# ScalarE's queries and keys ahead of the exponential, two buffers of shifted scores, and an earlier output in the sampling stage

## What was changed

In attention, `shifted` gets two buffers, chosen by the parity of the batch. GpSimd's subtraction therefore waits for the exponential of two batches before, not of the batch before. In each odd batch ScalarE evacuates the queries and keys first and takes the exponential of the previous batch behind them. In the sampling stage VectorE writes the last chunk's output of the previous image, and completes that image's statistics, behind the third product of the first chunk instead of at the chunk's end.

```diff
--- before.py
+++ after.py
@@ -68,7 +68,7 @@
 
         score = sb("score", [P, 2, 32, TOK])
         smax = sb("smax", [P, 2, 32])
-        shifted = sb("shifted", [P, 32, TOK])
+        shifted = sb("shifted", [P, 2, 32, TOK])
         prob = sb("prob", [P, 4, 32, 64])
         rsum = sb("rsum", [P, 2, 32])
         pT = sb("pT", [P, 4, 4, 2, TOK])
@@ -382,7 +382,7 @@
 
             def exps(m, n):
                 act.wait_ge(s_sub, BATCHES * m + n + 1)
-                act.activation(prob[:, n % 4, :, 0:TOK], shifted[:], ACT.Exp).then_inc(s_exp, 1)
+                act.activation(prob[:, n % 4, :, 0:TOK], shifted[:, n % 2], ACT.Exp).then_inc(s_exp, 1)
 
             def turned(v, m, a):
                 for w in range(4):
@@ -413,10 +413,10 @@
                     a = attended(n, first)
                     if a is not None:
                         turned(v, m, a)
+                    if n % 2 == 1 and n < BATCHES and not (last and n == BATCHES - 1):
+                        qk_evac(v, m, n // 2 + 1)
                     if n <= BATCHES and not (first and n == 0):
                         exps(m, n - 1)
-                    if n % 2 == 1 and n < BATCHES and not (last and n == BATCHES - 1):
-                        qk_evac(v, m, n // 2 + 1)
                     if a is not None:
                         attend_evac(v, m, a)
                     if n % 2 == 1 and n < BATCHES:
@@ -450,9 +450,9 @@
                     if n < BATCHES:
                         pool.wait_ge(s_max, BATCHES * m + n + 1)
 
-                        if not (first and n == 0):
-                            pool.wait_ge(s_exp, BATCHES * m + n)
-                        nc.gpsimd.tensor_tensor(shifted[:], score[:, n % 2], smax[:, n % 2].unsqueeze(2).to_broadcast([P, 32, TOK]),
+                        if not (first and n < 2):
+                            pool.wait_ge(s_exp, BATCHES * m + n - 1)
+                        nc.gpsimd.tensor_tensor(shifted[:, n % 2], score[:, n % 2], smax[:, n % 2].unsqueeze(2).to_broadcast([P, 32, TOK]),
                                                 ALU.subtract).then_inc(s_sub, 1)
                     if n <= BATCHES and not (first and n == 0):
                         pool.wait_ge(s_sum, BATCHES * m + n)
@@ -1208,6 +1208,9 @@
                         if c == 2:
                             reaches(m, p)
                         products(m, p, c, 2)
+                        if c == 0 and not start:
+                            output(m - 1, 1 - p, 3, None)
+                            complete(m - 1, 1 - p)
                         if c == 1:
                             farthest(m, p)
                         if c == CH - 1 and not (last and p == 1):
@@ -1218,9 +1221,6 @@
                         weigh(CH * m, c, 1)
                         if c > 0:
                             output(m, p, c - 1, stored(i, p, first))
-                        elif not start:
-                            output(m - 1, 1 - p, 3, None)
-                            complete(m - 1, 1 - p)
 
             pairs(dve, body)
             weigh(CH * (B - 1), 3, 2)
```

## The computation

```python
# shifted window attention: 7x7 windows (49 tokens), 8 heads of 8 channels
attn = einsum('whnd,whmd->whnm', q * hd ** -0.5, k) + rpb + mask
attn = softmax(attn, axis=-1)
x = einsum('whnm,whmd->whnd', attn, v) @ proj_weight.T + proj_bias
...
# deformable sampling: a 3x3 convolution gives two offsets per pixel and channel
coords = clip(offsets + grid)
mapped = bilinear(x, coords)      # four neighbours of each pixel
```

## The kernel as it stood

| what | value |
|---|---|
| time, median of 2 runs | 6887.76 us (6881.88 to 6893.65) |
| the profiled execution, time and span | 6905.38 us, 6903.6 us |
| PE busy | 5670.0 us (82%) |
| DVE busy | 5010.6 us (73%) |
| ACT busy | 3546.3 us (51%) |
| POOL busy | 2702.1 us (39%) |
| 600 to 1400 us (attention): PE, DVE, ACT, POOL busy | 672.70, 670.09, 589.10, 556.72 us |
| 2200 to 4660 us (sampling): PE, DVE, ACT, POOL busy | 2155.49, 1843.35, 1451.33, 463.69 us |

### Its profile

One profiled execution on the slowest core, in us unless ns is written; L12 is line 12 of the kernel. 1 busy time (PEld: TensorE's weight loads), 2 busy tenths in 40 slices (PEclk: granted clock), 3 DMA queues, 4 the chain that ended last, 5 costly groups with the idle time before them and its releaser, 6 DMA issues. The chain is left out here.

```text
span 6903.6 us, 240594 instructions
## 1 busy us (share of the span) xinstructions
PE 5670.0 (82%) x103779; PEld 3877.9 (56%) x103779; DVE 5010.6 (73%) x8502; ACT 3546.3 (51%) x5176; POOL 2702.1 (39%) x1572
## 2 busy tenths in 40 slices
PE   6888888888886888888888888887899968676666
PEld 4666666666664666666666666663555546333332
DVE  7888888888884777777777777788222245888887
ACT  5777777777775556655555566553323223111111
POOL 5766766676773111211121112110000000677777
PEclk9999999999998999999999999998999989666666
DMA  1101011011102232233223322327455455454544
GB/s 34 32 22 32 23 32 32 22 32 28 25 23 46 49 63 51 51 67 60 51 51 65 61 51 51 65 42 166 96 112 111 107 159 203 108 134 124 136 124 97
DMA packets 380025, 490.28 MB, mean 71 GB/s; under 512 B 295648, under 2 KB 331744, under 8 KB 360544
## 3 DMA queue, kind: packets, MB, share of 16 engines
q1 hardware_dynamic: 353376, 449.37, 28.0%
q0 software_dynamic: 25600, 25.74, 1.7%
HBM read 342.80 MB, written 132.11 MB: 69 GB/s over the span
## 5 line engine op out<-in xcount | busy, mean ns | idle before, releaser
L1890 POOL DMA_INDIRECT qu_code<-in_emb_t,qu_index x800 | 754.2, 943 | 1524.8 <-DVE qu_index L2016 1340.1
L781 PE MATMUL df_ps<-df_xc,df_wc 64*64 64x392 f32 x9216 | 915.7, 525 | 228.4 <-ACT df_u L928 145.8
L1095 DVE TENSOR_TENSOR df_terms<-df_dxy,df_wt 128x1568 f32<-128x1568 f32 x512 | 1059.0, 2078 | 3.6
L455 POOL TENSOR_TENSOR at_shifted<-at_score,at_smax 128x1568 f32<-128x1568 f32 x256 | 722.1, 2821 | 627.9 <-DVE at_smax L533 625.0
L1001 POOL TENSOR_TENSOR df_dy<-df_xd 128x600 f32<-128x600 f32 x64 | 177.3, 2770 | 1983.8 <-PE df_ps L811 1944.0
L300 PE MATMUL at_psR<-at_ident,at_prob 128*128 128x128 f32 x4096 | 583.2, 291 | 251.4 <-POOL at_prob L460 144.1
L781 PEld LDWEIGHTS df_ps<-df_xc,df_wc 64*64 64x64 f32 x9216 | 422.3, 142 | 629.0 <-issue 491.3
L460 POOL TENSOR_TENSOR at_prob<-at_prob,at_rsum 128x1568 f32<-128x1568 f32 x256 | 732.7, 2862 | 1.1 <-DVE at_rsum L541 1.1
L300 PEld LDWEIGHTS at_psR<-at_ident,at_prob 128*128 128x128 f32 x4096 | 473.2, 148 | 323.7 <-ACT at_on L397 125.1
L912 ACT ACTIVATE df_u<-df_ps,df_bc 64x84 f32<-64x84 f32 (+3 forms) x768 | 259.2, 337 | 759.4 <-PE df_ps L781 598.6
L810 PE MATMUL df_ps<-df_terms,df_minus 64*64 64x196 f32 x5120 | 582.8, 332 | 80.4 <-DVE df_rows L1104 49.9
(11 more groups left out here) (259 smaller groups left out, 13064.3 us busy)
## 6 DMA issues: line engine op xcount, KB each, us to landing
qu_z<-z SPq DMA_DIRECT2D x64, 1568.0 KB, 6.6
df_ahead<-x SPq DMA_DIRECT2D x64, 826.0 KB, 16.2
df_raw<-x SPq DMA_DIRECT2D x64, 826.0 KB, 11.3
br_x<-x SPq DMA_DIRECT2D x128, 392.0 KB, 5.5
z<-br_z SPq DMA_DIRECT2D x256, 196.0 KB
x<-at_frame SPq DMA_DIRECT2D x16, 1740.5 KB
at_xtok<-in_x SPq DMA_DIRECT2D x32, 784.0 KB, 8.4
x<-df_x2o SPq DMA_DIRECT2D x64, 392.0 KB, 4.0
```

The costliest lines, as they stand in the source:

```text
L455: nc.gpsimd.tensor_tensor(shifted[:], score[:, n % 2], smax[:, n % 2].unsqueeze(2).to_broadcast([P, 32, TOK]), ALU.subtract).then_inc(s_su ...
L781: mm = pe.matmul(ps[out, k, 0:LC], wc[half, 3 * row + x, out], xc[half, y:y + RC, x:x + W], start=start, stop=stop)
L1095: dve.tensor_tensor(terms[:, (5 * c + j) % 4].rearrange("p t (y x) -> p t y x", x=W), taps, wt[:, c % 2, 1].rearrange("p t (y x) -> p t y ...
L1890: pool.indirect_dma_start(out=code[0:rows, p, n, :], out_offset=None, in_=A["emb_t"], in_offset=bass.IndirectOffsetOnAxis(ap=index[0:rows, ...
```

## Timing with the edit

Change in run time: +1.2%.

The change makes the kernel slower: 6972.62 us median of 2 runs (6970.52 to 6974.72) against 6887.76 us before, a ratio of 1.0123 (95% interval 1.0101 to 1.0145). The profiled execution after has a span of 6968.7 us against 6903.6 us, a difference of 65.1 us where the medians differ by 84.9 us; single executions of the kernel before lay between 6881 and 6926 us over all runs. I therefore take shares of the time from the traces and totals from the timed runs.

The account below looks back on a forecast made before the run. The prediction saw VectorE almost back to back in attention, with the change acting on the two engines feeding it. It added 100 us for attention to 6888 and took off 30 for sampling: about 6955 us, range 6840 to 7035 us.

Parts of the forecast that it names:

- The copies cannot start before TensorE has made their product: Attention, ScalarE: copies moved ahead wait for TensorE's products of queries and keys, about 3.1 us in a pair of batches.
- The row sum starts late: Attention, VectorE: exponential behind both copies, row sum some 0.7 us later, value copy and transposes about 1.4 us later.
- the sampling term: Sampling stage: earlier output and completion let TensorE's convolution start about 1.4 us sooner; priced 1 us an image, 30 us.
- The way named for ending on the other side: Attention slack absorbs the later exponential entirely, convolution recovers 3 of 4.9 us per image: about 6800 us; faster by over 2%: 0.06.

## Review

### Why the prediction was right in direction, and where its sizes were off

The prediction was 6955 us, in a range from 6840 to 7035 us; the kernel took 6972.62 us.

**The main cause.** The new order on ScalarE makes the kernel slower by itself: with only the order changed, one buffer of shifted scores and the sampling stage as before, the kernel took 7000.12 us against 6898.47 us; with order and second buffer 6995.91 us, a ratio of 1.0142 (1.0121 to 1.0163). Before the change ScalarE took the exponential of the last batch while TensorE was still at the scores and at the product that the copies need. With the copies first ScalarE stands idle until that product is there: its waits for the product grew by 356.4 us over the stage, from 33.9 to 390.3 us, while its waits for GpSimd's difference, which the exponential reads, fell by 260.0 us, from 279.5 to 19.5 us. Then 3 us of copies stand before the exponential, and VectorE's row sum waits for it: 0.5 us before, 117.5 us after. The whole change costs 84.9 us.

**The copies cannot start before TensorE has made their product.** This step held. The prediction put the wait at about 3.1 us in each pair of batches; the trace after has 2.67 us in the pair at 1042 us and 390.3 us over 127 waits, 3.1 us on average. In that pair ScalarE stood idle until 1042.54 us, although the exponential's input was done at 1041.74 us, and took the exponential only at 1045.46 us, right behind the copy of the keys. The Trainium skill ("PSUM — Partial Sum Buffer", section "Engine vs sequencer instructions") says that the queues of ScalarE, VectorE and GpSimd are strictly first in, first out, and that TensorE's matmuls start and complete in program order. By that rule the exponential cannot slip into the wait once its input is ready, and the trace agrees.

**The row sum starts late.** The step said that it starts some 0.7 us later in a pair, that transposes and a copy behind it move back by about 1.4 us, and that the even batch absorbs a part. VectorE's new wait is 117.5 us over 89 waits, 1.3 us each and 0.9 us for each of 128 pairs, while its wait for scores shrank by 29.4 us; TensorE's transposes wait 102.2 us for a copy behind the exponential, and did not before. The prediction priced attention at 0.8 us a pair, 100 us; the attention half alone measured 97.4 us, with an interval from 83 to 112 us. The mechanism was right, but the 0.8 us were chosen between delays of 0.7 and 1.4 us and not worked out, so that the sum came within 3 us is in part luck.

**How the loss divides.** With ScalarE made to wait for the product but the exponential still ahead of the copies, attention's last maximum came 43.8 us later than before, against 91.4 us with the attention half of the change, and the kernel took 6950.24 us against 6902.31 us (a ratio of 1.0058 against 1.0142). With TensorE's product made ahead of the scores, attention ended 54.1 us sooner than in the attention half of the change and VectorE's wait for the exponential fell to 0.5 us. So two fifths to half of the loss came with the wait while the exponential stayed in front, and over half went when the product came early. Neither is a pure price: the first kernel also delays the copies, the second the scores. How the loss divides between the idle wait and the exponential behind late copies stays open.

**The second buffer.** The prediction said that it saves nothing by itself, and alone it measured a ratio of 1.0005 (0.9993 to 1.0018). It added that the buffer keeps the subtraction from waiting for the later exponential. That is so (with one buffer the subtraction waited 320.9 us for it), but nothing hung on it: the new order with one buffer had a ratio of 1.0153, with two 1.0142, each inside the other's interval. I had expected another 30 to 100 us from one buffer; that was wrong, because it counted a wait of GpSimd as time of the kernel.

**The sampling stage.** The prediction took 30 us off for the earlier completion of an image's statistics, for which ScalarE's offsets wait, and behind them TensorE's next convolution. Its direction was right and its size twice too large: the sampling half alone gave 13.7 us, a ratio of 0.9979 (0.9966 to 0.9992), 0.4 us an image where 1 us was priced. The wait that it was to shorten did go, from 145.8 to 6.1 us of TensorE's time. But the last two row sums, which stand ahead of that convolution in TensorE's order, now wait for products behind VectorE's pause: TensorE's waits for weighed rows rose from 50.7 to 163.3 us. The sum of the two went from 196.5 to 169.4 us, and to 172.0 us with the sampling half alone. So this exchange, which the prediction had named, gave 0.8 us an image there, near the 1 us priced. The step that failed is to take it for the whole: with the sampling half alone TensorE's idle time in the stage fell by only 17.3 us, from 352.7 to 335.4 us. Its idle time at the row sums for which the profile names no releaser rose from 21.9 to 36.3 us. The output that moved ahead also waits for TensorE's finishing sum, 36.3 us in that run and 40.3 us with the whole change, which the prediction left out. How much of the missing 16 us each of these makes is not shown.

**Sum.** 6888 + 100 - 30 gave about 6955 us; the parts measured 97.4 and -13.7 us, and the kernel took 6972.62 us. Most of the error of 17.6 us is the sampling term, though the interval of the whole change, 70 to 100 us, is wider than this error. The way named for ending on the other side, that slack in attention takes up the later exponential entirely, is ruled out by the 97.4 us.

### What to carry to other kernels

Before moving an instruction ahead on an in-order engine, look up what its own input waits for. If two instructions wait for different things, the one whose input is ready first belongs in front, and then fills the wait of the other for nothing. A second buffer is only worth what its reader or writer lacks: look for the wait that it removes on the engine that ends the loop, and not on one with slack. And when a completion is moved ahead of work that another engine also needs, subtract from the wait that goes the wait that comes.

### What the runs showed of the hardware

Idle time moved, and the lower clock moved with it. The rates of the trace after in windows of 4 us around the 5.99 us idle stretch (window, length, busy us and instructions of PE, PEld, DVE, ACT and POOL, then granted clock, DMA share and GB/s):

```profile
2944.00:2948.00 4.00, 1.73 (x44) 1.37 (x35) 1.32 (x3) 2.32 (x2) 0.00 (x0) 1.00 0.02 6
2948.00:2952.00 4.00, 0.28 (x4) 0.31 (x8) 2.90 (x4) 2.36 (x8) 0.00 (x0) 0.61 0.36 77
2952.00:2956.00 4.00, 4.00 (x56) 3.36 (x55) 4.00 (x5) 3.99 (x5) 0.00 (x0) 0.54 1.10 175
2956.00:2960.00 4.00, 4.00 (x69) 2.38 (x64) 4.00 (x4) 0.09 (x1) 0.00 (x0) 1.00 0.82 165
```

The granted clock was 1.00 in the window in which TensorE fell idle, 0.54 in the first full window of work behind it, near the lower of the two levels, 1.2 GHz, and 1.00 again after that. (It had been 0.83 and 0.74 in the two windows from 2936 to 2944 us, behind a shorter idle stretch of 2.24 us.) The matmuls of 196 columns in the row sums took 0.33 us right before the gap and 0.53 to 0.58 us behind it. In the trace before, the idle stretch stood ahead of the convolution, and the clock of 0.50 fell on the convolution (the second line is from TensorE's timeline):

```profile
3016.00:3020.00 4.00, 2.39 (x16) 1.15 (x20) 4.00 (x5) 3.95 (x9) 0.00 (x0) 0.50 1.45 231
...
3017.61 6.66 PE L781 MATMUL df_ps<-df_xc,df_wc 64*64 64x392 f32 x48 [6.21 <-ACT df_u L928]
```

The Trainium skill ("TensorE: Matmul & The Clock Gate", Part 1) has the same two states, 1.2 GHz after idleness and 2.4 GHz when busy; by that rule a moved idle stretch takes its slow start along, and the trace agrees. The change thus moved the slow matmuls from the convolution to the row sums instead of removing them. Over the stage, of the 9216 matmuls of the convolution 839 took more than 0.7 us before and 255 after; of the 29696 in the row sums 390 took more than 0.45 us before and 1858 after. TensorE's busy time over the stage stayed the same, 2198.30 us before and 2200.61 us after, so on balance the lower clock neither paid for the gain nor ate it:

```profile
2125.00:4676.00 2551.00, 2198.30 (x39422) 1654.39 (x39417) 1879.98 (x1983) 1474.94 (x2198) 488.10 (x199) 0.95 0.29 56
...
2220.00:4744.00 2524.00, 2200.61 (x39422) 1668.72 (x39422) 1844.21 (x1983) 1473.21 (x2198) 488.76 (x199) 0.94 0.28 56
```

VectorE's products can take longer while GpSimd works. In the trace after, one product of 128x1568 began at 2937.73 us and took 3.36 us beside GpSimd's work on the difference rows; the one at 2951.40 us, with GpSimd idle, took 1.78 us:

```profile
2935.82 3.62 POOL L1004 TENSOR_TENSOR df_dxy<-df_dy 128x1239 f32<-128x1239 f32 x1
...
2937.73 3.36 DVE L1095 TENSOR_TENSOR df_terms<-df_dxy,df_wt 128x1568 f32<-128x1568 f32 x1
...
2951.40 1.78 DVE L1095 TENSOR_TENSOR df_terms<-df_dxy,df_wt 128x1568 f32<-128x1568 f32 x1
```

GpSimd's instruction ended at 2939.44 us, and the slow product 1.65 us later, which is nearly the time of a whole product alone.

The mean of the 512 such products fell from 2078 to 2008 ns with the change, 36 us of VectorE's busy time. With the 128 products that read `df_dx` there are 640, and the traces show where the time went. Before, 171 of them overlapped an instruction of GpSimd and 122 of these took more than 1.9 us; after, 155 overlapped one and 106 took more than 1.9 us. Of those that overlapped none, 469 before and 485 after, the longest took 1.79 us. So fewer products now fall into GpSimd's work, and the lengthening over 1.78 us fell by 33 us. With the sampling half alone the counts are 155 and 105, so the moved completion does it; why the two engines then meet less often was not followed further.
